# Router logits with experts on partitions, W1's low parts made during the scatter, and a gate with f16 products whose bias and residual are added on TensorE

### What is the reference?

```python
# expert layer (x is the layer norm of h)
logits = x @ Wr + br                      # 8 experts
idx = argmax(logits); gates = take(softmax(logits), idx)
for ei in range(8):
    y = gelu(x @ W1[ei] + b1[ei]) @ W2[ei] + b2[ei]
    out = out + y * (gates * (idx == ei))

# gated layer (x is the layer norm of h), for v in (out, in):
xc = einsum('ngf,gf->ng', x.reshape(n, 64, 4), conv_w) + conv_b
xa = gelu(batchnorm(xc));  score = softmax(xa @ lin_w.T + lin_b)
# the 32 largest scores of each row are kept, the others set to 0
out_branch = (x @ weight) * kept(score_out)
in_branch  = (x * kept(score_in)) @ weight
h = h + out_branch + in_branch + bias
```

### What was edited?

The router's product now has the eight columns of Wr as the stationary operand, so the logits come out with experts on partitions; ScalarE adds the bias on the way out and TensorE turns them back in groups of four tiles. The loads of b_1 and b_2 move behind those of W1, and TensorE waits only for w_r and b_r. All eight low parts of W1 are made on VectorE, after the places are known; none on GpSimd. The layer norm before the router and before the gate writes only XN, and the transposes read it there. In the gated layer the logits and the full product use pairs of f16 parts (three products each); GpSimd makes the parts of each tile in the loop, and those of the weights once. The biases of the logits and of the output are added by one-row f16 products, the residual H by a product with the identity; ScalarE copies the logits out of PSUM, and VectorE's two additions to H become one. Declarations of semaphores, and the like, are left out below.

```diff
+            xat16 = sb("xat16", [128, 2, 2, 128], f16, st)
+            xgt16 = sb("xgt16", [128, 2, 2, KC, 128], f16, st)
+            ones16 = sb("ones16", [1, 128], f16, st)
+            lin_b16 = sb("lin_b16", [1, 2, 512], f16, st)
+            bias_g16 = sb("bias_g16", [1, 2, D], f16, st)
+            linT16 = sb("linT16", [128, 2, 512], f16, st)
+            wg16 = sb("wg16", [128, 2, KC, D], f16, st)
...
-                br = ins["L0_ffn_br"]
-                sp.dma_start(b_r[:], bass.AP(br.tensor, 0, [[0, 128], [1, EXPERTS]])).then_inc(router_in, 16)
-                sp.dma_start(b_1[:].rearrange("p (e f) -> p e f", e=EXPERTS), ins["L0_ffn_b1"].rearrange("e (f p) -> p e f", p=128)).then_inc(router_in, 16)
-            sp.dma_start(b_2[:], ins["L0_ffn_b2"].rearrange("(a e) d -> a (e d)", a=1)).then_inc(router_in, 16)
+                sp.dma_start(b_r[:], ins["L0_ffn_br"].rearrange("(e a) -> e a", a=1)).then_inc(router_in, 16)
             for e in range(EXPERTS):
                 sp.dma_start(W1_in(e), ins["L0_ffn_W1"][e].rearrange("(c p) f -> p c f", p=128)).then_inc(w1_in[e], 16)
+            with nc.allow_non_contiguous_dma(reason="small vectors onto partitions"):
+                sp.dma_start(b_1[:].rearrange("p (e f) -> p e f", e=EXPERTS), ins["L0_ffn_b1"].rearrange("e (f p) -> p e f", p=128)).then_inc(w2_in, 16)
+            sp.dma_start(b_2[:], ins["L0_ffn_b2"].rearrange("(a e) d -> a (e d)", a=1)).then_inc(w2_in, 16)
             for e in range(EXPERTS):
-                if e == EXPERTS // 2:
-
-                    sp.wait_ge(places_ready, 1)
-                sp.wait_ge(w1_lo_ready[e % 2], e // 2 + 1)
+                sp.wait_ge(w1_lo_ready, e + 1)
                 sp.dma_start(W2[:, e, :, :], ins["L0_ffn_W2"][e].rearrange("(c p) f -> p c f", p=128)).then_inc(w2_in, 16)
...
-            for e in range(0, EXPERTS, 2):
-                pool.wait_ge(w1_hi_ready, e + 1)
-                nc.gpsimd.tensor_tensor(W1_lo[:, e, :, :], W1_in(e), W1_hi[:, e, :, :], ALU.subtract).then_inc(w1_lo_ready[0], 1)
...
+            lin_flat = linT[:].rearrange("p j d -> p (j d)")
+            nc.gpsimd.tensor_scalar(linT16[:, 0, :], lin_flat, 1.0, 0.0, ALU.mult, ALU.add)
+            nc.gpsimd.tensor_scalar(wg16[:, 0, :, :], wg[:], 1.0, 0.0, ALU.mult, ALU.add).then_inc(gate_conv_ready, 1)
+            pool.wait_ge(gate_conv_ready, 2)
+            nc.gpsimd.tensor_tensor(linT16[:, 1, :], lin_flat, linT16[:, 0, :], ALU.subtract)
+            nc.gpsimd.tensor_tensor(wg16[:, 1, :, :], wg[:], wg16[:, 0, :, :], ALU.subtract).then_inc(gate_conv_ready, 1)
...
-                nc.gpsimd.tensor_copy(xat[:, u, :], xa[:, bass.ts(n, 128)])
-                nc.gpsimd.tensor_copy(xgt[:, u, :, :], xnT[:, :, bass.ts(n, 128)]).then_inc(gate_tile_copied, 1)
+                nc.gpsimd.tensor_copy(xat16[:, u, 0, :], xa[:, bass.ts(n, 128)])
+                nc.gpsimd.tensor_copy(xgt16[:, u, 0, :, :], xnT[:, :, bass.ts(n, 128)]).then_inc(gate_tile_cast, 1)
+                pool.wait_ge(gate_tile_cast, n + 1)
+                alone(pool)
+                nc.gpsimd.tensor_tensor(xat16[:, u, 1, :], xa[:, bass.ts(n, 128)], xat16[:, u, 0, :], ALU.subtract)
+                nc.gpsimd.tensor_tensor(xgt16[:, u, 1, :, :], xnT[:, :, bass.ts(n, 128)], xgt16[:, u, 0, :, :], ALU.subtract).then_inc(gate_tile_copied, 1)
...
-            evac_tiles(2)
+            def evac_logits(m):
+                if m == 0:
+                    act.wait_ge(router_in, 32)
+                act.wait_ge(logits_done, m + 1)
+                if m >= 2:
+                    act.wait_ge(logits_turned, m - 1)
+                nc.scalar.activation(logitT[:, m % 2 * 512:m % 2 * 512 + 512], bank(4 + m)[0:EXPERTS, :], ACT.Identity, bias=b_r[:, 0:1]).then_inc(logitT_ready, 1)
+
+            for t in range(TILES):
+                if t >= 7 and t % 4 == 3:
+                    evac_logits((t - 7) // 4)
+                act.wait_ge(xn_transposed, TILES + t + 1)
+                alone(act)
+                nc.scalar.activation(xnT[:, :, t * 128:(t + 1) * 128],
+                                     bank(t % 4)[:, 0:256].rearrange("p (c t) -> p c t", c=KC), ACT.Copy).then_inc(xnT_ready, 1)
+            evac_logits(3)
...
+            def gate_scores(n, u):
+                act.wait_ge(gate_logits_done, n + 1)
+                if not isinstance(n, int) or n >= 2:
+                    act.wait_ge(gate_top_done, n - 1)
+                alone(act)
+                nc.scalar.activation(L[:, u, :, :], bank(u).rearrange("p (j d) -> p j d", j=2), ACT.Copy).then_inc(gate_logits_ready, 1)
+
+            gate_scores(0, 0)
...
-                        dve.wait_ge(xnT_ready, TILES * (k - 1) + t + 1)
-                        nc.vector.tensor_scalar(xn[:, u, :], *args).then_inc(xn_ready, 1)
-                        if keep:
-                            nc.vector.tensor_scalar(XN[:, t, :], *args)
+                        nc.vector.tensor_scalar(XN[:, t, :], *args).then_inc(xn_ready, 1)
...
                 dve.wait_ge(w1_hi_ready, e + 1)
-                nc.vector.tensor_tensor(W1_lo[:, e, :, :], W1_in(e), W1_hi[:, e, :, :], ALU.subtract).then_inc(w1_lo_ready[1], 1)
-
-            w1_low(1)
-
-            dve.wait_ge(logits_done, 1)
-            dve.wait_ge(router_in, 64)
+                nc.vector.tensor_tensor(W1_lo[:, e, :, :], W1_in(e), W1_hi[:, e, :, :], ALU.subtract).then_inc(w1_lo_ready, 1)
+
+            dve.wait_ge(logits_turned, 4)
             flat = lambda a: a[:].rearrange("p t e -> p (t e)")
             over_e = lambda a: a.unsqueeze(2).to_broadcast([128, TILES, EXPERTS])
-            nc.vector.tensor_tensor(logit[:], bank(4)[:, 0:128].rearrange("p (t e) -> p t e", e=EXPERTS),
-                                    b_r[:].unsqueeze(1).to_broadcast([128, TILES, EXPERTS]), ALU.add)
-            dve.drain()
-            nc.vector.tensor_reduce(top[:], logit[:], AX.X, ALU.max)
-            dve.drain()
-            nc.vector.tensor_tensor(logit[:], logit[:], over_e(top[:]), ALU.subtract).then_inc(logits_shifted, 1)
+            raw = bank(4)[:, 0:128].rearrange("p (t e) -> p t e", e=EXPERTS)
+            nc.vector.tensor_reduce(top[:], raw, AX.X, ALU.max)
+            dve.drain()
+            nc.vector.tensor_tensor(logit[:], raw, over_e(top[:]), ALU.subtract).then_inc(logits_shifted, 1)
...
-            w1_low(3)
-            w1_low(5)
-            w1_low(7)
+            for e in range(EXPERTS):
+                w1_low(e)
...
                 if gate_has(n):
-                    dve.wait_ge(gate_logits_done, n + 1)
-                    nc.vector.tensor_tensor(L[:, u, :, :], bank(u).rearrange("p (j d) -> p j d", j=2), lin_b[:], ALU.add).then_inc(gate_logits_ready, 1)
-                if gate_has(n - 2):
-
-                    dve.wait_ge(gate_in_done, n + 1)
-                    nc.vector.tensor_tensor(H[:, n - 2, :], bank(6 + u)[:, 0:256], H[:, n - 2, :], ALU.add).then_inc(h_gated, 1)
-                if gate_has(n):
                     gate_top(n, u, 0)
                     gate_top(n, u, 1)
+                if gate_has(n - 2):
+
+                    dve.wait_ge(gate_in_done, n + 1)
+                    nc.vector.tensor_tensor(H[:, n - 2, :], bank(6 + u)[:, 0:256], ob[:, u, :], ALU.add).then_inc(h_gated, 1)
                 if gate_has(n - 1):
                     dve.wait_ge(gate_exp_ready, n)
                     nc.vector.reciprocal(einv[:, v, :], esum[:, v, :])
                 dve.drain()
                 if gate_has(n):
                     dve.sem_inc(gate_top_done, 1)
-                if gate_has(n - 1):
-                    nc.vector.tensor_tensor(H[:, n - 1, :], H[:, n - 1, :], ob[:, v, :], ALU.add)
-                    dve.drain()
...
-            pe.wait_ge(router_in, 64)
-            for n in range(TILES + 4):
-                if n < TILES:
-                    pe.wait_ge(xn_ready, TILES + n + 1)
-                    for c in range(KC):
-                        last = nc.tensor.transpose(bank(n % 4)[:, c * 128:(c + 1) * 128], xn[:, n % 4, c * 128:(c + 1) * 128], const("ident"))
-                    last.then_inc(xn_transposed, 1)
-                t = n - 4
-                if t >= 0:
-                    pe.wait_ge(xnT_ready, TILES + t + 1 + 4)
-                    for c in range(KC):
-                        last = nc.tensor.matmul(bank(4)[:, t * 8:(t + 1) * 8], xnT[:, c, t * 128:(t + 1) * 128], w_r[:, c, :],
-                                                start=(c == 0), stop=(c == KC - 1))
-            last.then_inc(logits_done, 1)
+            def logits(m):
+                pe.wait_ge(xnT_ready, TILES + 4 * m + 8)
+                for c in range(KC):
+                    last = nc.tensor.matmul(bank(4 + m)[0:EXPERTS, :], w_r[:, c, :], xnT[:, c, m * 512:(m + 1) * 512], start=(c == 0), stop=(c == KC - 1))
+                last.then_inc(logits_done, 1)
+
+            def turn_logits(m):
+                pe.wait_ge(logitT_ready, m + 1)
+                for t in range(4):
```

(99 more changed lines are left out.)

5 lines of the change are left out of this document (removed).

### What does the profiler show before the change?

One profiled execution on the slowest core, in us unless ns is written; L12 is line 12 of the kernel. 1 busy time (PEld: TensorE's weight loads), 2 busy tenths in 40 slices (PEclk: granted clock), 3 DMA queues, 4 the chain that ended last, 5 costly groups with the idle time before them and its releaser, 6 DMA issues.

```text
span 1518.7 us, 34028 instructions
## 1 busy us (share of the span) xinstructions
PE 1159.5 (76%) x11394; PEld 813.9 (54%) x11395; DVE 1032.2 (68%) x2228; ACT 678.5 (45%) x1366; POOL 535.5 (35%) x565
## 2 busy tenths in 40 slices
PE   5866788887788888889787508999918999876675
PEld 5732555565555555555565506777715666533333
DVE  7788878787687876778775641111137888859887
ACT  2331556665565655666667412332314333342222
POOL 7242826548273653827400260000042332201111
PEclk9876999999999999999998558999969999966655
DMA  4523120301212030121200861111030000000000
GB/s 159 172 60 70 46 53 5 85 12 47 55 44 56 5 84 14 47 53 31 58 2 2 279 213 38 33 35 34 22 107 1 0 0 0 1 1 11 14 14 17
DMA packets 72416, 75.26 MB, mean 50 GB/s; under 512 B 35074, under 2 KB 53891, under 8 KB 72163
## 3 DMA queue, kind: packets, MB, share of 16 engines
q1 hardware_dynamic: 69652, 66.42, 16.0%
q0 software_dynamic: 2640, 7.21, 1.4%
HBM read 38.15 MB, written 10.22 MB: 32 GB/s over the span
## 4 chain that ended last, share of the span: by engine, by line
issue 28%; PE 27%; DVE 23%; POOL 7%; DVEq 5%; SPq 4%; ACT 3%; DMA 3%; POOLq 0%; ACTq 0%
DVE row_max L1206 5%; DVE PT_lo L1220 4%; PE banks L1693 3%; PE banks L1652 3%; PE banks L1709 2%; PE banks L1887 2%; PE banks L1675 2%; PE banks L1676 2%; PE banks L1617 2%; DVE AT_lo L1427 1%; POOL hi L724 1%; PE banks L1626 1%; ACT AT_hi L1033 1%; POOL sorted_x L751 1%; DVE Lr L1520 1%
## 5 line engine op out<-in xcount | busy, mean ns | idle before, releaser
L1206 DVE TENSOR_REDUCE row_max<-banks 128x4 f32<-128x512 f32 x288 | 190.8, 683 | 83.7 <-PE banks L1652 61.2
L1220 DVE TENSOR_TENSOR PT_lo<-P,PT_hi 128x1024 f16<-128x1024 f32 (+1 forms) x192 | 217.7, 1137 | 3.4 <-ACT PT_hi L914 3.2
L906 ACT ACTIVATE P<-banks 128x1024 f32<-128x1024 f32 (+1 forms) x192 | 155.9, 812 | 135.5 <-DVE PT_lo L1220 113.7
L1652 PE MATMUL banks<-K,Q 128*128 128x256 f16 (+3 forms) x480 | 126.3, 313 | 86.1 <-DMA XN<-lo_k 39.3
L914 ACT ACTIVATE PT_hi<-P 128x1024 f16<-128x1024 f32 (+1 forms) x192 | 161.1, 839 | 0.3 <-PE banks L1693 0.3
L1675 PE MATMUL banks<-Q,K 128*128 128x512 f16 (+3 forms) x384 | 131.8, 343 | 4.4 <-DMA Qz<-shift 3.2
L1693 PE MATMUL banks<-V_hi,PT_hi 128*128 128x65 f16 x1152 | 131.4, 199 | 3.9 <-DVE PT_lo L1220 3.9
L1693 PE MATMUL banks<-V_lo,PT_hi 128*128 128x64 f16 x1152 | 131.4, 197 | 0.0
L1693 PE MATMUL banks<-V_hi,PT_lo 128*128 128x65 f16 x1152 | 131.1, 198 | 0.0
L1676 PE MATMUL banks<-Qz,XN 128*128 128x512 f16 (+3 forms) x384 | 128.7, 343 | 0.0
L1652 PEld LDWEIGHTS banks<-K,Q 128*128 128x128 f16 x480 | 47.3, 101 | 134.0 <-DVE row_max L1206 63.4
(11 more groups left out here) (259 smaller groups left out, 3040.7 us busy)
## 6 DMA issues: line engine op xcount, KB each, us to landing
W<-in_L_ffn_W SPq DMA_DIRECT2D x16, 1024.0 KB, 10.4
x_in<-in_x SPq DMA_DIRECT2D x16, 512.0 KB, 3.9
K<-hi SPq DMA_DIRECT2D x64, 128.0 KB, 2.3
Q<-hi SPq DMA_DIRECT2D x32, 128.0 KB, 2.3
Q<-lo_q SPq DMA_DIRECT2D x32, 128.0 KB, 2.3
Qz<-hi SPq DMA_DIRECT2D x32, 128.0 KB, 2.3
XN<-lo_k SPq DMA_DIRECT2D x32, 128.0 KB, 2.3
sorted_x<-zeros POOLq DMA_DIRECT2D x23, 128.0 KB, 4.7
```

The costliest lines, as they stand in the source:

```text
L906: nc.scalar.activation(P[:, s % 3, 0:w], bank(2 * (s % 2), 2)[:, 0:w], ACT.Exp).then_inc(probs_ready, 1)
L1206: nc.vector.tensor_reduce(row_max[:, h, 4 * u:4 * u + 4], bank(at).rearrange("p (c t) -> p c t", c=4), AX.X, ALU.max).then_inc(row_max_rea ...
L1220: nc.vector.tensor_tensor(PT_lo[:, s % 3, 0:w], P[:, s % 3, 0:w], PT_hi[:, s % 3, 0:w], ALU.subtract).then_inc(PT_lo_ready, 1)
L1652: last = nc.tensor.matmul(dst, Q2[:, par, h, b * T + q * 128:b * T + (q + 1) * 128], K2[:, par, h, b * T + ks[0] * 128:b * T + (ks[-1] + 1 ...
```

### What were the times without the change?

| what | value |
|---|---|
| measured time, median of 3 (lowest, highest) | 1520.99 us (1518.43, 1524.29) |
| the profiled execution, its time and its span | 1520.82 us, 1518.7 us |
| granted TensorE clock, mean over the span | 0.868 |
| busy over the span | PE 1159.5 us (76%), DVE 1032.2 (68%), ACT 678.5 (45%), POOL 535.5 (35%) |
| last transpose of the layer norm for the experts to the first slot product | about 856 us to 917 us |
| gated layer's loop over tiles, and the end | 1359 us to 1519 us |
| granted clock in 845 to 875 us, and in 1420 to 1440 us | 0.50, 0.50 |
| the normalised tile, written twice (L1149, L1151) | 409 and 406 ns each |

### What was predicted before the run?

VectorE was taken to bound both the router's chain from logits to places and the gate's loop. The sum was 25 - 1 + 2 + 3 = 29 us less, so 1492 us, with a range of 1480 to 1506 us.

### Did it help?

Faster: a run takes 1.4% less time than it did.

The changed kernel took 1501.15 us (median of 4, 1496.75 to 1502.42) against 1521.72 us before, measured together. The ratio is 0.9859, with a 95% interval of 0.9836 to 0.9883: 20.6 us less. The profiled execution took 1496.75 us, with a span of 1494.9 us.

A forecast was written before the change was run, and what follows sets the result against it.

The forecast's parts named there:

- 1.55 us less per tile, 25 us in the loop: Gate's loop: a tile falls from 9.34 to 7.8 us, and 16 x 1.55 gives 25 us less.
- The forecast's three parts: Gate's loop, per tile: bias addition 0.69 us, one addition to H 0.43 us, drain and TensorE waits about 0.5 us.
- The 0.5 us per tile for waits and a drain: Gate's loop: a drain and some VectorE waits for TensorE go away, about 0.5 us a tile as an estimate.
- The router's stretch: From logits to first slot: places about 8.5 us earlier, scatter beside low parts 5.5 us longer, net 3 us less.
- The steps: Router: 4.55 us wait gone, copies shrink to 0.2 us, high parts delay the exponential, eight low parts slow the scatter.
- The layer norm written once: Layer norm with a single write: saves 2 us.
- 1 us was forecast: Ahead of the gate's loop: the second cast on GpSimd costs 1 us.
- The strongest way to the other side: Scatter and gate: 16 issues at 2.46 us, first slot 12 us later, loop tile still 9.34 us; about 1531 us; slower 0.02.
- that ring: Gate's loop: exponentials, GpSimd's difference and TensorE at half clock form a cycle as long as VectorE's work, 9.34 us a tile.

### Why was the prediction right about the direction and 8 us too high about the size?

The forecast was 29 us less, 1492 us, with a range of 1480 to 1506 us. Measured were 20.6 us less, 1501.15 us, ratio 0.9859 (0.9836 to 0.9883).

**The main cause of the gain: VectorE sets the gate's loop, and the change took work off it.** The prediction said so, and it holds. The loop went from 144.1 us to 128.9 us between its first and last search operation. With the gated layer's part of the change alone the kernel took 1501.2 us (ratio 0.9894, 0.9853 to 0.9935), and its loop 127.9 us. When the copy of the logits was given back to VectorE the loop took 141.6 us (one execution). When the products were put back to f32, with all else as changed, it took 127.3 us: the f16 products, the most visible part of the change, do not shorten it. TensorE had its work per tile done in time in either form: it was busy for 69 and 74 us of 100, and VectorE for 91.78 us in both.

**The term that was too large: 1.55 us less per tile, 25 us in the loop.** The tile went from 9.34 to 8.42 us, so 0.92 us, and the loop got 15.2 us shorter. (The forecast's three parts add up to 1.62 us; it went on with 1.55.) The two removed operations were sized rightly: the groups before have 16 x 0.69 = 11.1 us for the bias and 6.8 us for the second addition, together 17.9 us. Two things around them were not.
- The prediction let all other operations keep their durations. But `nmx`, which writes two numbers per row with the sign changed, went from 239 to 558 ns, 5.1 us over 16 tiles. Before, the two additions kept VectorE away until GpSimd's difference of 1.26 us was over; with them gone it meets it, and waits until it ends. With `nmx` made by ScalarE, which also takes its own 0.16 us off VectorE, the loop took 123.5 us: some 5 us of gain were lost in this place. In the Trainium skill, "SBUF — State Buffer", section "Who interferes with whom", `tensor_scalar` can take the port pair that VectorE shares with GpSimd, and the one that issues second is blocked for the whole instruction of the first; the trace agrees, with 1.16 us for an operation that takes 0.16 us when GpSimd is idle.
- The 0.5 us per tile for waits and a drain, 8 us in all, were mostly not there to gain. VectorE's idle time at these places of the loop was 10.0 us before (3.1 for TensorE's output product ahead of one addition to H, 2.5 ahead of the other, 4.4 ahead of the bias without the first tile's) and 7.2 us after, all of it now ahead of the first search operation: a gain of 2.8 us. The estimate had counted gaps that stay whatever the instruction behind them is.

So 17.9 + 2.8 - 5.1 = 15.6 us, against 15.2 us measured.

**The router's stretch: forecast 3 us less, measured 5.2 us less, by larger terms on both sides.** The steps were right in kind. VectorE no longer sits in a low part when the logits come, and the small copies shrank from up to 3.88 us to 0.2 us. ScalarE's four high parts do hold the exponential (7.20 us in the chain), and the low parts do slow the scatter. The places came 12.9 us earlier and not 8.5 us. Of these, 6.0 us are logits that VectorE could use sooner, 22.4 us after attention's last addition instead of 28.5 us, and the sum had no term for them: TensorE started 4.8 us after that addition instead of 8.8 us, no longer waiting for the load of b_1, and then needed 17.7 us until the logits were ready instead of 19.7 us. The latter goes with both the new form of the product and the granted clock, 1.00 from 845 to 855 us where it was 0.50, and no run separates the two. Only 0.7 us came between the logits and the exponential, since the wait for the high parts (7.4 us) took the place of the low part and of a subtraction that had been held up (3.43 us, now 0.29 us). The remaining 6.2 us lie behind the exponential, nearly all of them in two copies of 2.58 and 3.88 us that now take 0.17 us. Then the scatter took 4.6 us longer (forecast: 5.5 us). And the prediction had no term for what follows: the first sorted rows came 7.7 us after the last scatter issue instead of 4.6 us, while the last of W2's 8 MB was still on its way (0.68 of the DMA engines busy from 902 to 908 us, 0.33 at the same point before). That the extra 3.1 us are those loads was only read from the trace, not tested. With the router's part alone this stretch took 76.2 us, against 81.3 us before, and the whole time had a ratio of 0.9984 (0.9964 to 1.0004): alone it is hardly measurable. With the exponential ahead of the high parts the first sorted rows came another 6.4 us earlier and the kernel took 1491.39 us, ratio 0.9804 (0.9772 to 0.9836).

**The layer norm written once: forecast 2 us less, measured 5.2 us less.** The term was mis-sized: most of the second write's 16 x 0.32 = 5.1 us lay on the path. The 32 transposes took 6.25 us in the chain instead of 10.37 us. Before, the weight loads of every tile waited 0.35 us for VectorE, which wrote each tile twice, two operations that start 0.32 us apart, so 0.65 us a tile. With one write VectorE needs 0.35 us a tile and TensorE 0.39 us. The clock explains little of this, as 25 transposes ran in 5 us at 0.54 after, and 17 in 5 us at 0.50 before. The batch norm's products behind them took 6.88 us instead of 7.96 us; there the clock was 1.00 after, and 0.50 and then 0.79 before. That all this belongs to the gated layer's part is shown by the kernel with that part alone (36.8 us for this stretch) and the one without it (42.4 us). TensorE's loop was written out in the same part, and no run separates that from the write; that the write is the cause is read from the waits.

**What the sum left out: 2.7 us ahead of linear attention.** The one-time splits of the weights and biases run while the gathered rows are added. VectorE takes five small operations between two groups of rows, and GpSimd's four splits meet VectorE's additions, two of which take 1.03 us instead of 0.47 us. The start of the gate's loop costs 1.6 us, where 1 us was forecast.

Together: 29 us forecast, 9.8 less in the loop, 2.2 and 3.2 more in the router's stretch and the layer norm, 2.7 and 0.6 lost ahead of linear attention and of the gate's loop, which makes 21.3 us, beside 20.6 us measured. The forecast came nearer than its terms, as errors of opposite sign partly cancelled.

**The strongest way to the other side did not come about.** It had the loop stay at 9.34 us because ScalarE, GpSimd and TensorE at the half clock close a ring. The kernel with `nmx` made by ScalarE, so with ScalarE's share of that ring made longer, took 7.9 us a tile, so the ring is at least that short. It also had all 16 scatter issues at 2.46 us; eight took 1.8 to 2.5 us, and the other eight 0.97 us.

### What carries over to other kernels?

Where one engine sets a loop, price a change by what leaves that engine, and take idle time into the sum only where a row names the wait that goes away. Then look where the neighbours' operations will stand relative to each other once the loop is shorter: an operation on VectorE that ran just behind one of GpSimd can end up under it and wait for all of it. Where one engine feeds another, look at the waits of TensorE's weight loads too, since its products can look busy without a gap while VectorE sets the pace. In a stretch that one small result releases, ask what the producing engine does in the meantime: putting the exponential of the router's logits ahead of 7.2 us of work that nobody needed yet gained 6.4 us of it.

### What did the runs show of the hardware that was not expected?

**GpSimd's indirect DMA issues kept step with VectorE's two-input operations.** The timeline after, VectorE and GpSimd, from the places on:

```profile
872.28 17.70 DVE L1322 TENSOR_TENSOR W_lo<-W,W_hi 128x2048 f16<-128x2048 f32 x8
873.06 2.47 POOL L752 DMA_INDIRECT sorted_x<-XN,pos  x1 [134.34 <-DVEq L1384]
875.83 1.81 POOL L752 DMA_INDIRECT sorted_x<-XN,pos  x1 [0.30 <-issue]
877.94 1.88 POOL L752 DMA_INDIRECT sorted_x<-XN,pos  x1 [0.30 <-issue]
880.13 1.89 POOL L752 DMA_INDIRECT sorted_x<-XN,pos  x1 [0.31 <-issue]
...
892.41 0.97 POOL L752 DMA_INDIRECT sorted_x<-XN,pos  x1 [0.30 <-issue]
```

Eight low parts start 17.70 / 8 = 2.21 us apart, and from the second issue on the issues beside them follow 2.11 to 2.20 us apart; behind them they follow 1.27 us apart. So each issue gets its turn once per low part. The traffic is not what slows them: the DMA engines were as busy in 888 to 902 us (1.08), where most issues took 0.97 us, as in 880 to 888 us (1.06). The same section of "SBUF — State Buffer" in the Trainium skill infers that VectorE's `tensor_tensor` leaves descriptor generation alone. Here, with an indirect DMA that has its row numbers in SBUF, it does not, and the measurement decides: some 0.92 us more for most of the issues (1.89 us instead of 0.97 us).

**A TensorE that looks fully busy can be paced by VectorE.** In the layer norm ahead of the gate TensorE's products were busy for 5.00 us of 5 in two windows before (1335 to 1345 us), with 0.50 granted. But its weight loads were busy for only 2.17 and 2.46 us in them, and waited 0.35 us for VectorE at every tile. With each tile written once the loads were busy for 4.94 us of 5 (1330 to 1335 us, 0.54 granted), and in the next window the granted clock was 1.00. Whether the denser work is what raised the clock was not tested.

**The unchanged first 830 us spread by 9 us between executions**, from 826.8 to 836.2 us, where all stretches behind them repeat within 1.6 us for the same code.
